# Alternating x and V-weight loads, column-group token means, and three prologue units moved into the first head

### What is the reference?

```python
def _layernorm(x, axis=-1, eps=1e-5):
    m = jnp.mean(x, axis=axis, keepdims=True)
    v = jnp.var(x, axis=axis, keepdims=True)
    return (x - m) / jnp.sqrt(v + eps)
# x: (4, 2048, 2048) float32; 16 heads of 128
xn = _layernorm(x, axis=-1)
# attention
q, k, v = heads(xn @ Wq.T), heads(xn @ Wk.T), heads(xn @ Wv.T)
probs = jax.nn.softmax(jnp.einsum('bhqd,bhkd->bhqk', q, k) * 128 ** -0.5, axis=-1)
attn = merge(jnp.einsum('bhqk,bhkd->bhqd', probs, v)) @ Wo.T
# dense layer plus one of 8 experts of rank 16, chosen per token
base_out = jnp.einsum('bsd,od->bso', xn, W_base) + b_base
expert_idx = jnp.argmax(softmax(xn @ router_W.T), axis=-1)
h = jnp.einsum('bsd,erd->bser', xn, A) * one_hot(expert_idx, 8)[..., None]
delta = jnp.einsum('bser,eor->bso', h, Bw)
x = x + attn + base_out + delta * 2.0
```

### Which lines change?

- x tiles 0 and 1 are stored by token halves like tiles 2 and 3 before (`SPLIT`), and their four half loads alternate with the four quarters of the first V weights. Their means are taken by 128 tokens (`mean_tokens`), and the first four V units are done in parts as the loads land, with filler matmuls (`spin`) between.
- The means of token tiles 4 to 7 are taken in column groups: sixteen matmuls into four 32-column strips (`token_parts`), a copy and a subtraction on VectorE, and two matmuls that add the strips (`token_mean`).
- V units 14 and 15, K unit 3 and the spreading of tile 7's mean and deviation leave the prologue and become units "V0", "K0" and "S" of head 0's fill; their evictions, the centring of tile 7 and the scaling of tiles 6 and 7 are done by VectorE during that head.
- The K weights of head 1 are loaded ahead of the last row-major tile; PSUM banks of the prologue rotate by one; sums of squares and variances of tiles 0 to 3 move in the order; x for the output is read in 512-byte pieces for both halves.

```diff
 EPS = 1e-5
 LAG = 3
 NP = 5
-SPLIT = (2, 3)
+SPLIT = (0, 1, 2, 3)
 BY_ROW = (5, 6, 7)
 
 PRO = (("V", 0), ("V", 1), ("V", 2), ("V", 3), ("K", 0), ("Q", 0), ("V", 4), ("V", 5), ("V", 6), ("V", 7), ("K", 1),
...
-       ("Q", 1), ("V", 8), ("V", 9), ("V", 10), ("V", 11), ("K", 2), ("V", 12), ("V", 13), ("V", 14), ("K", 3),
-       ("V", 15))
+       ("Q", 1), ("V", 8), ("V", 9), ("V", 10), ("V", 11), ("K", 2), ("V", 12), ("V", 13))
...
 def slot_units(h):
 
+    if h == 0:
+
+        return [("K", 0, 16), ("K", 1, 16), ("S", 7, 1), ("K", 2, 16), ("V0", 14, 16), ("V0", 15, 16), ("K0", 3, 16),
+                ("Q", 0, 16), ("Q", 1, 16), ("K", 3, 16)] + [("V", i, 16) for i in range(4)]
     if h < 15:
         units = [("K", s, 16) for s in range(4)] + [("Q", s, 16) for s in range(2)]
         if h < 12:
...
         def xslice(c, s):
 
-            if s == 1:
-                return xn_s[:, 2 * XT:4 * XT].rearrange("p (t c k) -> p t c k", c=NC_, k=128)[:, :, c, :]
+            if s < 2:
+                return xn_s[:, 2 * s * XT:(2 * s + 2) * XT].rearrange("p (t c k) -> p t c k", c=NC_, k=128)[:, :, c, :]
             return xn4[:, 2 * s:2 * s + 2, c, :]
...
         @block.gpsimd
         def _(e):
-            def load_x(i):
-                for half in range(2):
+            def load_x(i, halves=(0, 1)):
+                for half in halves:
                     o = i * XT + half * (XT // 2)
                     e.dma_start(out=xn_s[:, o:o + XT // 2], in_=x_d[i, :, half * (XT // 2):(half + 1) * (XT // 2)]
                                 ).then_inc(d_x[2 * i + half], 16)
...
-            load_x(0)
-            load_x(1)
-
-            for k in range(2):
-                e.dma_start(out=wslot(0)[:, k * 1024:(k + 1) * 1024], in_=wv_d[0, 0][:, k * 1024:(k + 1) * 1024]
-                            ).then_inc(d_w0[k], 16)
-            for part in range(1, 4):
+
+            for part in range(4):
+                load_x(part // 2, (part % 2,))
                 e.dma_start(out=wslot(part), in_=wv_d[0, part]).then_inc(d_wv[part], 16)
             load_wkq(0)
...
                     e.wait_ge(t_s1, 4)
                 if k == 2:
                     e.wait_ge(s_mv, 2)
+                    e.dma_start(out=wslot(6), in_=wk_d[1]).then_inc(d_wk[1], 16)
                 e.dma_start(out=xt_s[k % 2].rearrange("p (t w) -> p t w", w=D), in_=xt_d[k]).then_inc(d_xt[k], 16)
                 load_x(i)
-            load_wkq(1)
+            e.dma_start(out=wslot(7), in_=wq_d[1]).then_inc(d_wq[1], 16)
             e.dma_start(out=bw_s[:], in_=bw_d).then_inc(d_bw, 16)
             e.dma_start(out=aw_s[:], in_=aw_d).then_inc(d_aw, 16)
-            e.wait_ge(t_pro, len(PRO))
+            e.wait_ge(t_unit, unit_done(0, "V0", 15))
...
-            centre(0)
-            centre(1)
+            centre_tokens(0)
+            centre_tokens(1)
             square_parts(0)
+            centre_tokens(2)
+            by_token(0)
+            centre_tokens(3)
             square_parts(1)
-            by_token(0)
             evict_kq("K", 0)
             by_token(1)
+            token_parts(4)
             centre_tokens(4)
             evict_kq("Q", 0)
+            token_parts(5)
             scale(0, (0,))
             centre_tokens(5)
+            token_parts(6)
             scale(0, (1,))
             centre_tokens(6)
             square_parts(2)
+            token_parts(7)
             scale(1, (0,))
             centre_tokens(7)
             by_token(2)
             mean_parts(4)
             scale(1, (1,))
+            centre(4)
             square_parts(3)
-            centre(4)
             row_moments(5, 0)
             evict_kq("K", 1)
             by_token(3)
             centre(6)
             row_moments(7, 0)
             evict_kq("K", 2)
-            diagonals(7)
-            centre(7)
             scale(2)
             scale(3)
-            evict_kq("K", 3)
+            diagonals(7)
             scale(4)
+            scale(5)
...
+                if kind == "S":
+                    e.wait_ge(s_cen, 14)
+                    e.tensor_copy(mb_s[:, TW:2 * TW], src[:, 0:TW]).then_inc(s_mean, 1)
+                    e.tensor_copy(rb_s[:, 7 * TW:8 * TW], src[:, TW:2 * TW]).then_inc(s_ev, 1)
+                    e.wait_ge(s_mean, means_before(NX))
+                    for half in range(2):
+                        e.wait_ge(d_x[14 + half], 16)
+                        e.tensor_sub(xchunks(7, half), xchunks(7, half), rows(mb_s, 1)).then_inc(s_cen, 1)
+                if kind == "V0":
+                    e.wait_ge(a_rt, 3)
+                    e.tensor_scalar(vbuf(0, idx), src, r_s[:, idx:idx + 1], 1.0, ALU.mult, ALU.mult).then_inc(s_ev, 1)
+                if kind == "K0":
+                    e.wait_ge(a_rstd, 7)
+                    e.wait_ge(s_ev, unit_done(0, "S", 7))
+                    e.tensor_mul(kbuf(0)[:, 3 * 512:4 * 512], src, rb_s[:, 3 * 512:4 * 512]).then_inc(s_ev, 1)
 
             for h in range(H):
...
-                        scale(4 + t)
+                    if h == 0 and t in (7, 8):
+
+                        scale(t - 1)
...
-            for i in range(2):
-                square(i, 0)
-                square(i, 1)
+                    e.activation(vbuf(0, t), pro_psum(m), AF.Copy, scale=r_s[:, t:t + 1]).then_inc(a_ev, 1)
+
+            square(0, 0)
+            square(0, 1)
             rstd(0)
+            square(1, 0)
+            square(1, 1)
+            evict_v(0, 1)
             rstd(1)
-            evict_v(0, 1, 2, 3)
+            evict_v(2, 3)
             square(2, 0)
             square(2, 1)
             square(3, 0)
             rstd(2)
             square(3, 1)
             evict_v(4, 5)
+            square(4, 0)
             rstd(3)
-            square(4, 0)
             square(4, 1)
             evict_v(6, 7)
             row_rstd(5)
...
             evict_v(11)
             spread_rstd(6)
             last_row_moments()
+            evict_v(12, 13)
             row_rstd(7)
-            evict_v(12, 13)
-            spread_rstd(7)
...
+            def token_parts(t):
+
+                e.wait_ge(d_x[t], 16)
+                if t >= 5:
+                    e.wait_ge(s_mp, 2 * (t - 4))
+                for c in range(NC_):
+                    last = e.matmul(quarter(bank(0), c)[:, 0:128], lhsT=mean_s[:, 0:32], rhs=xtok(c, t),
+                                    start=(c < 4), stop=(c >= NC_ - 4), tile_position=(0, 32 * (c % 4)))
+                last.then_inc(t_m1, 1)
+
+            def token_mean(t):
+
+                e.wait_ge(s_mean, t)
+                for k in range(2):
+                    e.wait_ge(s_mp, 2 * (t - 4) + k + 1)
+                    last = e.matmul(bank(1)[:, 0:128], lhsT=comb_s[:], rhs=mp_s[:, k * TW:k * TW + 128],
+                                    start=(k == 0), stop=(k == 1))
+                last.then_inc(t_m2, 1)
...
-            mean_whole(0)
-            mean_whole(1)
-
             outs = [pro_bank(t) for t in range(4)]
-            for c in range(4):
-                if c % 2 == 0:
-                    e.wait_ge(d_w0[c // 2], 16)
-                for t in range(2):
-                    if c == 0:
-                        e.wait_ge(s_cen, 1)
-                    e.matmul(outs[t], lhsT=xtok(c, t), rhs=wv(c), start=(c == 0), stop=False)
-            for part in range(4):
-                if part >= 1:
-                    e.wait_ge(d_wv[part], 16)
-                for t in range(2 if part == 0 else 0, 4):
-                    if part == 2 and t == 2:
-                        by_token(0)
-                    if part % 2 == 0:
-                        e.wait_ge(s_cen, 2 * (t // 2) + part // 2 + 1)
-                    for c in range(4 * part, 4 * part + 4):
-                        last = e.matmul(outs[t], lhsT=xtok(c, t), rhs=wv(c), start=(c == 0), stop=(c == NC_ - 1))
-                    if part == 3:
-                        last.then_inc(t_pro, 1)
-                if part == 0:
-                    square_parts(0)
-                if part == 1:
-                    variance(0)
-                    square_parts(1)
-                if part == 2:
-                    variance(1)
+
+            def v_part(t, part):
+
+                e.wait_ge(d_wv[part], 16)
+                if part < 2:
+                    e.wait_ge(s_c2, t + 1)
+                else:
+                    e.wait_ge(s_cen, t + 1)
+                for c in range(4 * part, 4 * part + 4):
+                    last = e.matmul(outs[t], lhsT=xtok(c, t), rhs=wv(c), start=(c == 0), stop=(c == NC_ - 1))
+                if part == 3:
+                    last.then_inc(t_pro, 1)
+
+
+            mean_tokens(0)
+            spin(24)
+            v_part(0, 0)
+            spin(16)
+            mean_tokens(1)
+            spin(16)
+            v_part(1, 0)
+            for t in range(2):
+                v_part(t, 1)
+            square_parts(0)
+            mean_tokens(2)
+            variance(0)
+            for part in range(2):
```

(205 more changed lines are left out.)

### Where does the old version spend its time?

One profiled execution on the slowest core, in us unless ns is written; L12 is line 12 of the kernel. 1 busy time (PEld: TensorE's weight loads), 2 busy tenths in 40 slices (PEclk: granted clock), 3 DMA queues, 4 the chain that ended last, 5 costly groups with the idle time before them and its releaser, 6 DMA issues.

```text
span 1054.4 us, 14362 instructions; the slowest of 8 cores (1052.8 to 1054.4 us)
## 1 busy us (share of the span) xinstructions
PE 1036.1 (98%) x5081; PEld 480.9 (46%) x5081; DVE 370.6 (35%) x580; ACT 362.4 (34%) x342; POOL 54.5 (5%) x106
## 2 busy tenths in 40 slices
PE   4999999999999999999999999999999999999998
PEld 2454444444444444444444444444446444444445
DVE  2378633343433433333333343344446211011011
ACT  3354334344343434343444434355456300000000
POOL 4010100000000000001000000001000000000000
PEclk9999999999999999999999999999999999999999
DMA  9999720202053020202520210212422187677821
GB/s 133 168 169 169 116 49 1 40 1 41 15 79 69 1 41 1 40 1 40 80 41 1 41 26 16 40 41 45 76 41 41 23 180 155 145 157 140 151 89 40
DMA packets 32852, 72.30 MB, mean 69 GB/s; under 512 B 3216, under 2 KB 15760, under 8 KB 32400
## 3 DMA queue, kind: packets, MB, share of 16 engines
q0 software_dynamic: 14688, 54.57, 32.1%
q1 hardware_dynamic: 13344, 8.43, 3.0%
q10 hardware_dynamic: 4752, 8.39, 2.1%
HBM read 117.55 MB, written 8.39 MB: 119 GB/s over the span
## 4 chain that ended last, share of the span: by engine, by line
PE 98%; DMA 1%; DVE 1%; issue 0%; POOL 0%; DVEq 0%; POOLq 0%
PE PPJ L978 20%; PE PPJ L997 16%; PE PAV L1052 10%; PE P L1035 10%; PE PPJ L987 10%; PE P L1109 5%; PE P L952 5%; PE PPJ L952 3%; PE PPJ L1109 3%; PE PAV L1109 2%; PE PAV L952 2%; PE PAV L825 2%; PE PPJ L825 2%; PE PAV L837 1%; DMA xn_s<-x 1%; PE PPJ L837 1%
## 5 line engine op out<-in xcount | busy, mean ns | idle before, releaser
L687 ACT ACTIVATE p_s<-P,c_s 128x1024 bf16<-128x1024 f32 x256 | 284.5, 1113 | 396.0 <-PE P L1035 334.5
L978 PE MATMUL PPJ<-xn_s,w_s 128*128 128x512 bf16 x960 | 228.1, 379 | 0.0
L511 DVE TENSOR_TENSOR sum_s<-sum_s,p_s 128x1024 bf16<-128x1024 bf16 x240 | 164.5, 685 | 108.2 <-ACT p_s L687 107.4
L997 PE MATMUL PPJ<-w_s,xn_s 128*128 128x512 bf16 x768 | 179.5, 379 | 0.0
L1035 PE MATMUL P<-q_s,k_s 128*128 128x512 bf16 x512 | 152.3, 379 | 0.0
L1052 PE MATMUL PAV<-p_s,v_s 128*128 128x512 bf16 x512 | 151.9, 379 | 0.2 <-DVE attn_s L516 0.2
L978 PEld LDWEIGHTS PPJ<-xn_s,w_s 128*128 128x128 bf16 x960 | 94.0, 98 | 113.2
L997 PEld LDWEIGHTS PPJ<-w_s,xn_s 128*128 128x128 bf16 x768 | 75.1, 98 | 90.6
L987 PE MATMUL PPJ<-xn_s,w_s 128*128 128x512 bf16 x480 | 113.9, 379 | 0.0
L1035 PEld LDWEIGHTS P<-q_s,k_s 128*128 128x128 bf16 x512 | 49.9, 98 | 60.6 <-issue 0.9
L1052 PEld LDWEIGHTS PAV<-p_s,v_s 128*128 128x128 bf16 x512 | 49.7, 98 | 58.9 <-issue 1.1
(11 more groups left out here) (132 smaller groups left out, 589.4 us busy)
## 6 DMA issues: line engine op xcount, KB each, us to landing
xn_s<-x POOLq DMA_DIRECT2D x16, 512.0 KB, 26.5
w_s<-wk POOLq DMA_DIRECT2D x16, 512.0 KB, 6.8
w_s<-wq POOLq DMA_DIRECT2D x16, 512.0 KB, 8.7
w_s<-wb POOLq DMA_DIRECT2D x16, 512.0 KB, 6.4
w_s<-wo POOLq DMA_DIRECT2D x16, 512.0 KB, 7.2
y<-v_s ACTq DMA_DIRECT2D x31, 256.0 KB, 3.9
w_s<-wv POOLq DMA_DIRECT2D x15, 512.0 KB, 12.8
v_s<-x SPq DMA_DIRECT2D x16, 256.0 KB, 3.9
```

What stands on the lines that cost most here:

```text
L511: e.tensor_add(sumbuf(h), sumbuf(h), pbuf(g)).then_inc(s_coll, 1)
L687: e.activation(pbuf(g), PS[turn(h, t) % 2][:], AF.Exp, bias=c_s[:, 0:1], scale=SCALE).then_inc(a_turn, 1)
L978: last = e.matmul(two(out, idx), lhsT=wk(h + 1, c), rhs=xslice(c, idx), start=(c == 0), stop=(c == NC_ - 1))
L997: last = e.matmul(out, lhsT=xtok(c, idx), rhs=wv(c), start=(c == 0), stop=(c == NC_ - 1))
```

### How fast was the old version?

| | |
|---|---|
| three runs | 1056.38, 1057.81, 1275.87 us (median 1057.81) |
| profiled execution | 1056.01 us, span of the slowest core 1054.4 us (cores 1052.8 to 1054.4) |
| TensorE matmuls busy | 1036.1 us, 98% of the span |
| TensorE weight loads / VectorE / ScalarE busy | 480.9 / 370.6 / 362.4 us |
| chain that ended last | TensorE 98%, DMA 1%, VectorE 1% |
| granted TensorE clock | full in all 40 slices |
| x, weights and row-major x by GpSimd's queue | 54.57 MB, 32.1% of the DMA engines' span |

### Faster or slower?

About level: a run takes 0.30% more time than it did.

The changed kernel took 1060.33 us in the median of twelve runs, the kernel before 1057.43 us in as many beside it. The ratio of the comparable runs is 1.0030, with a 95% interval of 1.0022 to 1.0038: slower by about 3.2 us (0.0030 x 1056), which is small and clear of noise. In four of those runs before and two after, a die ran at a lower clock; they are left out of the ratio. The ten after that remain have a median of 1060.1 us.

What follows compares the result with a forecast made beforehand. TensorE, busy for 1036 of 1054 us, was taken to bound the kernel; 0.6 (opening) + 1.8 (means) + 0.4 (centring wait) - 1.0 (bank wait, loads) gave about 1.8 us less: 1055.2 us, 1052 to 1058.5 in 8 of 10 cases.

Steps and rivals of the forecast that it cites:

- the term for the opening: Prologue: alternating x and weight loads lets V work begin near 13 us and gains about 0.6 us.
- The sum for the opening: Opening: last x quarter lands at about 29.5 us, centred by 31.5 us, K unit starts at about 38.1 us, against 38.99 us.
- strongest counter-case: Head 0: the earlier second weight load delays the last row-major tile's moments; head 0 stalls some 4 us, giving 1060 us.
- 0.4 us for all loads: Charge of 0.4 us for loads that TensorE, now ahead, catches up with.
- That VectorE simply has too much to do there: Rival in the load-swap experiment: head 0 waits stay within 0.4 us of 2.2 us, ratio stays at 1.003; no chance given.
- The bank behind the short unit: Head 0: the K unit behind unit S waits for a PSUM bank whose eviction takes 0.69 us; 0.6 us charged.
- The column-group means: Means of four token tiles: 0.6 us at most each instead of 1.05 us, saving 1.8 us for four.
- the vanished wait for the centring of tile 7: The 0.4 us wait for centring tile 7 disappears, a gain of 0.4 us.
- The woven units: Head 0: weaving in V 14, V 15 and K 3 moves 48 matmuls, removes none and gains nothing itself.

### Why was the prediction wrong?

The prediction was a gain of about 1.8 us; the kernel lost 3.2 us.

**Main cause: the alternating opening.** The step that failed is the term for the opening, a gain of 0.6 us, together with a cost that the sum left out, that of the clock. With the old opening put back and every other part of the change kept, the kernel took 1056.6 us and its ratio to the kernel before fell from 1.0030 to 1.0006, that is by 2.5 us. The loss in the opening has two parts, and the prediction missed both.

- *The clock.* The change starts V work 9 us sooner, in small pieces with gaps between them. TensorE idles for 1.5 us until a quarter of x lands and for 1.1 us until it is centred, and then on some cores its granted clock falls to the lower level: 0.66 of full between 25 and 30 us on one core, where eight matmuls took 3.3 us instead of 1.9 us. In ten executions 27 of 80 cores had a mean clock of 0.997 or 0.998, and the slowest core, which sets the time, was one of them in nine; it was 1.9 us longer on average than the slowest core at full clock. With 44 filler matmuls put into the two gaps, no core of 72 lost clock and the kernel was 1.5 us faster by its ratio (1.0016 instead of 1.0030), though part of that may lie in shorter waits in head 0. The prediction has no term for the clock: in the one profiled execution of the old order it was full throughout, and what the new gaps would do was not asked. The Trainium skill, "TensorE: Matmul & The Clock Gate", "Part 1: The HAM clock gate", says that "the default state is throttled, and activity releases the throttle"; the 0.66 of full behind the two gaps agrees with that direction.
- *The sum for the opening*, up to the start of the K unit behind the first four V units. It let the last x quarter's mean start when the quarter lands, at 29.5 us, its V work at 31.5 us, and the K unit at 38.1 us (the terms as written make 38.2). Measured were 30.5, 32.9 and 39.6 us, the last against 39.0 us before. The mean started late because TensorE was still behind with the V work of the quarter before, which had itself waited for its load (1.5 us) and its centring (1.1 us). Every quarter repeats the series load, mean, centring, V work; the sum counted it once. From that V work to the K unit the sum was right: 6.6 us expected, 6.7 us measured. A gain of 0.6 us was expected, a loss of 0.85 us (0.63 us and the variance product still to come) was measured on the slowest core, and 1.2 us from core averages. Putting the old order back brought the K unit to 38.7 us.

**Second cause: a late load.** The prediction named as its strongest counter-case that the K weights of head 1, now ahead of the last row-major tile, delay its moments, and that head 0 then stalls; it gave that 4 us and left it out of the sum, charging 0.4 us for all loads. It came true at a smaller size: the tile landed at 93.7 us, 16.3 us after its issue, ScalarE waited 4.2 us for it, and of the 2.2 us that TensorE waited early in head 0 on the slowest core, 1.3 us came from it (0.2 to 1.9 us by core). With the two loads swapped those waits were gone on every core. What that is worth in time is less sure: the ratio fell from 1.0030 to 1.0019, 1.2 us, with overlapping intervals, and with the old opening in place the swap brought 0.7 us on cores at full clock. That VectorE simply has too much to do there is refuted as the cause of these waits by the same run, since its work did not change.

**The bank behind the short unit.** The spreading of tile 7's mean and deviation is a unit of two short products in head 0, and the K unit behind it needs the PSUM bank of the unit in front at once. This mechanism was forecast rightly and a little small: 0.6 us charged, 0.9 us measured (0.8 to 1.0 us by core), the whole round from the last matmul to the end of the 0.69 us eviction and back. It stays when the loads are swapped.

**The column-group means.** Right: 0.45 us instead of 0.90 us each, 1.8 us for four, and with the vanished wait for the centring of tile 7 (0.4 us) the kernel was 1.2 us ahead at the start of head 0 in spite of its opening. With opening and loads both put right, 1055.35 us (ratio 0.9998, interval 0.9989 to 1.0007), cores at full clock were 0.7 us shorter than before: the gain (1.8 + 0.4 us) is there and mostly used up by the 0.9 us bank wait and a wait of 0.6 us instead of 0.2 us for the normalisation of the first head. Why that last wait grew was not tried. In the time of the slowest core the gain is not clear of noise.

**The woven units.** The prediction had V units 14 and 15 and K unit 3 move into head 0 at no cost beyond that bank wait, since TensorE limits that stretch anyway. The sum of the terms above, 1.8 + 0.4 - 0.9 - 0.4 = 0.9 us, against 0.7 us measured leaves little room for another cost, but no run put these units back alone.

### What carries over to other kernels?

Starting an engine's work sooner gives nothing if the last load still sets the end of the phase; work out when the last piece can be finished, with the whole series load, mean, centring, matmul for each piece, and see where the new gaps fall. On eight cores the time is that of the slowest, so a clock drop on a third of the cores is a loss in nearly every execution: look at the mean clock of each core over all executions, not at the one that was profiled. When a load is moved up a shared queue, ask who waits for the one that it passes.

### What did the runs show of the hardware?

Behind gaps of 1.5 and 1.1 us the granted clock fell on some cores and not on others of the same execution, with the same program and nearly the same times. The old opening is not quite free of it either: 4 of 232 cores of the kernel before, and 7 of 80 in the kernel that has the old order with the new layout (0.78 between 20 and 25 us on one of them). In the changed kernel cores with a mean clock of 0.998 span 1.5 us more on average than those at full clock, cores at 0.997 3.1 us more. A load moved ahead on GpSimd's queue delayed the next one: the last row-major tile landed 13.5 to 16.9 us after its issue in the three kernels that load the K weights in front of it, and 11.0 to 13.5 us after in the two changed ones that load them behind it.
